# Score banks, row tiles, exponentials and kept outputs in the attention of a fused image and text block

## The chip, the cores and the metric

The kernel runs on all 8 cores of one Trainium2 chip as one launch. Each core computes one of the 8 samples by itself; nothing is exchanged between cores. The time is the device time of the slowest core, in microseconds (us), as the median of several runs.

## What is computed

For each sample, 192 rows of length 512 come from a state-space kernel (exponentials and sines of 64 states), 128 rows of text stand behind them, and the 320 rows pass one transformer block: attention with 32 heads of 16 elements over 8 key and value heads, and a feed-forward part whose weights are rounded to -1, 0, 1 and whose rows are rounded to whole numbers. The attention is what the change touches:

```python
q = (x @ Wq.T).reshape(batch, seq, 32, 16).transpose(0, 2, 1, 3)
k = (x @ Wk.T).reshape(batch, seq, 8, 16)...      # repeated for 4 query heads each
scores = scale * jnp.einsum('bhqd,bhkd->bhqk', q, k)
weights = jax.nn.softmax(scores.astype(jnp.float32), axis=-1)
attn = jnp.einsum('bhqk,bhkd->bhqd', weights, v)
h = h + attn_out @ Wo.T + bo
```

## The kernel before

Each engine has its own program, written out by hand; engines wait for one another by semaphores, and each works strictly in the order of its program. PSUM has 8 banks of 128 x 512 numbers.

The scores are computed twice. First by query rows: for the softmax one needs the largest score of each row. A **row unit** r (0 to 39) computes two tiles of 128 rows x 320 keys, `rows(r)` (L495), and VectorE takes the largest of each row of both tiles in one instruction, `maximum(r)` (L1314). The tiles stand in banks 2 and 3 for even r and 4 and 5 for odd r, so unit r waits for the maxima of unit r - 2 (L511). After five units the maxima of one key head g (0 to 7) are transposed, `transpose_maxima(g)` (L517), turned into shifts by VectorE (L1319) and loaded as two more rows of the query stack by the DMA queue of SyncE.

Then, ten units later (LAG), the scores are computed by keys, with the shift in the same product: a **score unit** n = r - 10 has two heads h, `scores(n, h)` (L535), each 128 keys x 320 queries (two narrow matmuls of 64 keys each where n % 5 is 4). Head 0 has bank 0 and head 1 bank 1; `scores(n, h)` waits for the exponential of unit n - 1 and the same head (L545). ScalarE takes one exponential for each head (L926 to L929).

The exponentials are multiplied with the values, `weighted` (L555), in the units with n % 10 in 6, 7, 8, 9, 0 and 1; nothing of that kind stands in the units with n % 10 in 2 to 5. There the outputs of the pair p of key heads, which ScalarE has copied (L906), are transposed by token (`by_token`, L577, at n % 10 = 3), divided by their sums on VectorE (`normalise`, L1328), turned back (`turn_outputs`, L589, at n % 10 = 5) and copied to `aT` and `aT2` by VectorE, `keep_outputs` (L1343), three copies for each pair. In VectorE's program they stand one unit ahead of the turning back. `transpose_maxima(4)` and `(6)` wait for these copies (L530), and so do the weighted values of the next pair (L562).

The order in one step of TensorE is: head 0's scores, the transpose of maxima where there is one, the rows, head 1's scores, then the spreading of heads and projections in the first units, the weighted values, the work on outputs (L610 to L652). In the first ten row units no scores stand between; there TensorE spreads the rounded parts of queries and keys over partitions (`spread`, L479), ScalarE copies them (L875), and VectorE works on the parts' rests (L1295, L1301) among its maxima (L1312). Ahead of the first exponential ScalarE loads its table. In units 2 to 11 ScalarE also sums parts of the down weights, one 128x512 pass each (L812).

## Time and profile before

| | |
|---|---|
| median of 3 runs | 191.71 us (191.47 to 192.7) |
| the profiled execution | 193.55 us; span of its slowest core (core 6) 191.7 us |
| spans of the 8 cores | 188.2 to 191.7 us |
| mean granted TensorE clock of the cores | 0.939 to 0.993; core 6 0.985 |
| busy on core 6 | TensorE 138.8 us (72%), VectorE 129.1 (67%), ScalarE 125.4 (65%), GpSimd 58.5 (30%) |
| maxima of rows | 40 instructions, 32.7 us |
| exponentials | 80 instructions, 32.7 us |

The span begins at the first instruction of a core and ends with its last. The attention of this core, from the first rows to the last exponential, goes from 71.5 to 142.9 us; the feed-forward part follows. All rows quoted below are of core 6. Matmuls are pipelined, so a row with several matmuls lasts longer than the distance from one to the next. A bracket at the end of a timeline row gives the idle time of that engine just before it and whom it waited for.

### The profile page before, as it was taken

The numbers are of one execution on the slowest core, as the hardware profiler recorded it, in microseconds if no ns is written. First come the engines' busy times: TensorE is split into PE (matmuls) and PEld (weight loads), VectorE is DVE, ScalarE is ACT, GpSimd is POOL, SyncE is SP. The second block draws the span as 40 slices with busy tenths as digits, with TensorE's granted clock in tenths as the row PEclk, the third lists the DMA queues.
The fourth block names the chain that finished last, engine by engine and source line by source line (L and its number), as shares of the span: only waits on it lengthen the run. The fifth ranks groups of instructions, "written<-read, shape, count | busy, mean of one in ns | idle before, by whom it ended". The sixth has DMA issues, their size and how long they took to land.

```text
span 191.7 us, 3671 instructions; the slowest of 8 cores (188.2 to 191.7 us)
## 1 busy us (share of the span) xinstructions
PE 138.8 (72%) x1418; PEld 80.8 (42%) x1418; DVE 129.1 (67%) x269; ACT 125.4 (65%) x251; POOL 58.5 (30%) x68
## 2 busy tenths in 40 slices
PE   0004002723869989969999899899998999899970
PEld 0003002723759967636633533434334444345540
DVE  1999999974335156964566977965674848887730
ACT  3999999992656554476899657666455147688500
POOL 2002099995561800000780097000000422211000
PEclk9999999999999999996999999999999999999997
DMA  6999999994079923034000100000000000000020
GB/s 173 238 316 304 323 368 309 332 318 140 7 238 268 313 77 86 4 86 120 1 6 2 28 3 5 0 1 5 0 0 0 0 3 0 0 0 3 0 109 27
DMA packets 6594, 20.19 MB, mean 105 GB/s; under 512 B 1010, under 2 KB 3570, under 8 KB 4658
## 3 DMA queue, kind: packets, MB, share of 16 engines
q1 hardware_dynamic: 6578, 19.97, 34.1%
q8 instruction: 11, 0.18, 0.5%
q14 instruction: 5, 0.04, 0.1%
HBM read 17.67 MB, written 0.66 MB: 96 GB/s over the span
## 4 chain that ended last, share of the span: by engine, by line
PE 58%; ACT 18%; issue 10%; DVE 6%; POOL 4%; DMA 2%; POOLq 0%; DVEq 0%; ACTq 0%
PE banks L428 6%; PE banks L600 6%; PE banks L445 6%; PE banks L514 6%; PE banks L548 5%; PE banks L570 5%; PE banks L694 3%; PE banks L715 3%; ACT work L781 3%; PE banks L492 3%; PE banks L573 2%; PE banks L552 2%; PE banks L698 2%; POOL work L1052 2%; DMA quantised_weights<-params 2%
## 5 line engine op out<-in xcount | busy, mean ns | idle before, releaser
L1317 DVE TENSOR_REDUCE maxima<-banks 128x2 f32<-128x640 f32 x40 | 32.7, 819 | 11.7 <-PE banks L514 11.3
L929 ACT ACTIVATE raw_weights<-banks 128x320 f32<-128x320 f32 x40 | 15.9, 441 | 9.3 <-PE banks L548 6.1
L929 ACT ACTIVATE work<-banks 128x320 f32<-128x320 f32 x40 | 16.8, 438 | 6.9 <-PE banks L548 4.7
L548 PE MATMUL banks<-work 98*128 98x320 bf16 x64 | 18.9, 311 | 2.2 <-ACT work L929 1.4
L428 PE MATMUL banks<-work 128*32 128x16 f32 x576 | 11.5, 215 | 10.2 <-issue 8.6
L514 PE MATMUL banks<-work 96*128 96x320 bf16 x80 | 18.1, 309 | 0.6 <-ACT work L877 0.5
L293 DVE TENSOR_TENSOR work<-work,banks 128x768 f32<-128x768 f32 x16 | 14.2, 943 | 4.1 <-PE banks L428 4.1
L428 PEld LDWEIGHTS banks<-work 128*32 128x32 f32 x576 | 11.0, 156 | 11.0 <-issue 8.9
L1085 POOL TENSOR_SCALAR quantised_weights<-raw_weights,inverse_weight_scales 128x2048 int16<-128x2048 f32 x4 | 7.8, 1973 | 24.9 <-DMA work<-quantised_weights 24.9
L810 ACT ACTIVATE quantised_weights<-raw_weights 128x2048 bf16<-128x2048 f32 x8 | 15.2, 1916 | 0.0
L694 PE MATMUL banks<-quantised_weights,raw_weights 128*128 128x512 bf16 x64 | 14.6, 379 | 0.6 <-DVE work L1435 0.5
L445 PE MATMUL banks<-quantised_weights,attention_weights 128*128 128x128 f32 (+2 forms) x72 | 14.8, 365 | 0.0
L407 PE MATMUL banks<-constants 128*128 128x128 f32 x8 | 2.0, 438 | 16.2 <-DVE moments L1181 16.2
L548 PEld LDWEIGHTS banks<-work 98*128 98x128 bf16 x64 | 6.1, 98 | 16.3 <-ACT work L929 6.2
L445 PEld LDWEIGHTS banks<-quantised_weights,attention_weights 128*128 128x128 f32 x72 | 12.6, 238 | 0.1
L600 PE MATMUL banks<-attention_weights,raw_weights 128*128 128x512 f32 x24 | 12.0, 609 | 0.0
L1095 POOL TENSOR_SCALAR row_scalars<-row_scalars 128x1 f32<-128x1 f32 x3 | 0.7, 226 | 36.8 <-DVE row_scalars L1388 36.8
L1090 POOL TENSOR_SCALAR quantised_weights<-raw_weights,inverse_weight_scales 128x2048 int16<-128x2048 f32 x4 | 7.8, 1972 | 10.6 <-DVE inverse_weight_scales L1237 10.6
L819 ACT ACTIVATE quantised_weights<-raw_weights 128x512 bf16<-128x512 f32 x16 | 10.0, 628 | 0.6 <-DMA raw_weights<-w_down 0.6
L945 ACT ACTIVATE raw_weights<-banks,row_scalars 128x512 f32<-128x512 f32 x10 | 6.8, 682 | 5.5 <-PE banks L694 4.7
L415 PE MATMUL banks<-constants,work 128*128 128x128 f32 x4 | 1.1, 431 | 12.3 <-DVE work L1251 12.3
L1435 DVE SCALAR_TENSOR_TENSOR work<-banks,row_scalars,raw_weights 128x512 f32<-128x512 f32 x10 | 7.5, 746 | 3.6 <-ACT raw_weights L945 3.3
(236 smaller groups left out, 320.2 us busy)
## 6 DMA issues: line engine op xcount, KB each, us to landing
raw_weights<-w_gate SPq DMA_DIRECT2D x4, 1024.0 KB, 13.2
raw_weights<-w_up SPq DMA_DIRECT2D x4, 1024.0 KB, 25.7
raw_weights<-w_down SPq DMA_DIRECT2D x4, 1024.0 KB, 10.4
quantised_weights<-spreads SPq DMA_DIRECT2D x1, 1152.0 KB, 15.9
attention_weights<-wq SPq DMA_DIRECT2D x1, 1024.0 KB, 19.2
attention_weights<-wo SPq DMA_DIRECT2D x1, 1024.0 KB, 31.5
work<-work SPq DMA_DIRECT2D x12, 80.0 KB, 2.9
out<-raw_weights SPq DMA_DIRECT2D x2, 256.0 KB
```

The source lines that it names most:

```text
L293: return tt(SF[k % RING][u].rearrange("p g (j a q) -> p (g j) a q", j=HJ, a=NP), (cosq, sinq)[u][:, c, :].unsqueeze(2).to_broadcast(shape) ...
L428: ins = mm(kernel_bank(k)[NA * j:NA * j + NA, i, :], SF[k % RING][u][:, i, NA * j:NA * j + NA], T[:, HJ * (CH * k + i) + j, :], start=(u = ...
L445: ins = mm(bank[PROJ[n]][:, tokens], w, xT[:, c, tokens], start=(c == 0), stop=(c == FC - 1))
L514: ins = mm(bank[R0 + 2 * (r % 2) + k][:, 0:SEQ], qsf[p][0:KR, 128 * t:128 * t + 128], ks[0:KR, 2 * p + t // 10, :], start=True, stop=True)
L548: ins = mm(o, ks[0:KR + 2, g, 128 * (u // 2):128 * (u // 2) + 128], qs[g // 2][0:KR + 2, GRP * (g % 2) + 2 * (u % 2) + h, :], start=True, ...
L570: ins = mm(o, vt[:, ch, g, :], pr[p % 2][:, 2 * gp + ch, j, :], start=(ch == 0), stop=False)
L600: return mm(bank[OUTB[t]], a, wo[:, pair, :], start=(pair == 0), stop=(pair == PAIRS - 1))
L694: ins = mm(bank[b[n % 2]], xqT[t % 2][:, c, :], w[:, c, 512 * n:512 * n + 512], start=(c == 0), stop=(c == FC - 1))
L810: A(junk, raw_slot[slot], ACT.Abs, accum_out=acc[:, m, r:r + 1]).then_inc(s_abs, 1)
L819: A(q_piece[2][3][:, cut], raw_slot[piece][:, cut], ACT.Abs, accum_out=acc[:, 2, k:k + 1]).then_inc(s_abs, 1)
L929: A(dst, bank[h][:, 0:SEQ], ACT.Exp).then_inc(s_e, 1)
L1317: v.reduce_max(mx[:, 2 * r:2 * r + 2], ps[:, k:k + 2, 0:SEQ], axis=AX.X).then_inc(s_mr, 1)
```

## The change

PSUM is divided anew: banks 0 to 3 hold scores (0 and 1 for even n, 2 and 3 for odd n), banks 4 and 5 hold the two tiles of a row unit, for all r. A score unit waits for the exponential of unit n - 2. One exponential takes both heads, 128x640. The row tile k of unit r waits for the maximum of tile k of unit r - 1, and VectorE takes the maxima tile by tile, two instructions of 128x320 where there was one of 128x640. In TensorE's order both heads' scores stand at the head of a step, ahead of the transpose of maxima; both row tiles follow while r is under 10, and from r = 10 on the second row tile stands behind the weighted values. The copies of the turned outputs, three for each pair, move from VectorE's program to ScalarE's, at the unit of the turning back behind its exponential, except those of the last pair, which stay where they were.

```diff
-        TOTALS, R0 = 7, 2
+        TOTALS, R0 = 7, 4
...
+        def keep_outputs(copy, eng, p):
+            for half in range(NORMS - 1):
+                cut, turned = slice(CUTS[half], CUTS[half + 1]), bank[OA0 + half]
+                eng.wait_ge(s_to, 2 * p + half + 1)
+                copy(aT[:, p, cut], turned[:, cut]).then_inc(s_an, 1)
+            copy(aT2[:, p, :]..., turned[:, 128:NH]...).then_inc(s_an, 1)
...
-                def rows(r):
+                def rows(r, k):
...
-                    if r >= 2:
-                        pe.wait_ge(s_mr, r - 1)
-                    for k in range(2):
-                        t = 2 * unit + k
-                        ins = mm(bank[R0 + 2 * (r % 2) + k][:, 0:SEQ], ...)
-                    ins.then_inc(s_m, 1)
+                    if r == 0:
+                        pe.wait_ge(s_q1, k + 1)
+                        pe.wait_ge(s_r1, k + 1)
+                    else:
+                        pe.wait_ge(s_mr, 2 * r + k - 1)
+                    t = 2 * unit + k
+                    mm(bank[R0 + k][:, 0:SEQ], ...).then_inc(s_m, 1)
...
-                    if n >= 1:
-                        pe.wait_ge(s_e, 2 * n + h - 1)
-                    o = bank[h][:, 0:SEQ]
+                    if n >= 2 and h == 0:
+                        pe.wait_ge(s_e, n - 1)
+                    o = bank[2 * (n % 2) + h][:, 0:SEQ]
...
                     if 0 <= n < ALL:
                         scores(n, 0)
+                        scores(n, 1)
                     if r > GU and r % GU == 1 and r < ALL + GU:
                         transpose_maxima(r // GU - 1)
                     if r < ALL:
-                        rows(r)
-                    if 0 <= n < ALL:
-                        scores(n, 1)
+                        rows(r, 0)
+                        if r < UNITS:
+                            rows(r, 1)
...
                     for w in at.get(n, ()):
                         weighted(*w)
+                    if UNITS <= r < ALL:
+                        rows(r, 1)
...
-                        for h in range(2):
-                            act.wait_ge(s_sc, 2 * n + h + 1)
-                            A(dst, bank[h][:, 0:SEQ], ACT.Exp).then_inc(s_e, 1)
+                        k = 2 * (n % 2)
+                        act.wait_ge(s_sc, 2 * n + 2)
+                        A(dst, ps[:, k:k + 2, 0:SEQ], ACT.Exp).then_inc(s_e, 1)
...
+                    if n >= UNITS and n % UNITS == BY_TOKEN + TURN_OUT:
+                        keep_outputs(nc.scalar.copy, act, n // UNITS - 1)
...
                 def maximum(r):
-                    dve.wait_ge(s_m, r + 1)
-                    k = R0 + 2 * (r % 2)
-                    v.reduce_max(mx[:, 2 * r:2 * r + 2], ps[:, k:k + 2, 0:SEQ], axis=AX.X).then_inc(s_mr, 1)
+                    for k in range(2):
+                        dve.wait_ge(s_m, 2 * r + k + 1)
+                        v.reduce_max(mx[:, 2 * r + k:2 * r + k + 1], bank[R0 + k][:, 0:SEQ], axis=AX.X).then_inc(s_mr, 1)
```

## Rows read from the trace of the kernel before

**Rows 1.** Table by stage: stretch, length, busy us and instructions by engine, PEclk, DMA.

```profile
86.00:88.00 2.00, 1.29 (x6) 0.74 (x7) 0.54 (x3) 1.21 (x4) 0.00 (x0) 0.76 0.51 138
88.00:90.00 2.00, 2.00 (x9) 1.39 (x8) 0.96 (x3) 1.20 (x3) 0.00 (x0) 0.50 0.48 128
...
96.00:106.00 10.00, 9.62 (x83) 3.54 (x83) 6.71 (x12) 9.80 (x32) 4.02 (x3) 1.00 0.02 4
```

**Rows 2.** Chain that ended last, in order: start us, us, what.

```profile
96.42 0.28 PE banks L514 x2
...
97.75 0.27 PE banks L514 x2
```

**Rows 3.** Page's costliest groups: line, engine, shapes, count, busy us, mean ns.

```profile
L1317 DVE TENSOR_REDUCE maxima<-banks 128x2 f32<-128x640 f32 x40 | 32.7, 819 | 11.7 <-PE banks L514 11.3
...
L929 ACT ACTIVATE work<-banks 128x320 f32<-128x320 f32 x40 | 16.8, 438 | 6.9 <-PE banks L548 4.7
...
L810 ACT ACTIVATE quantised_weights<-raw_weights 128x2048 bf16<-128x2048 f32 x8 | 15.2, 1916 | 0.0
...
L819 ACT ACTIVATE quantised_weights<-raw_weights 128x512 bf16<-128x512 f32 x16 | 10.0, 628 | 0.6 <-DMA raw_weights<-w_down 0.6
```

**Rows 4.** Timelines of TensorE and VectorE, row units 3, 4, 6 and 7.

```profile
75.58 0.44 PE L514 MATMUL banks<-work 96*128 96x320 bf16 x2
...
76.26 0.44 PE L514 MATMUL banks<-work 96*128 96x320 bf16 x2
...
80.43 0.44 PE L514 MATMUL banks<-work 96*128 96x320 bf16 x2
...
76.25 0.49 DVE L1299 SCALAR_TENSOR_TENSOR work<-banks,work 128x320 f32<-128x320 f32 x1 [0.70 <-ACT work L869]
76.66 0.81 DVE L1317 TENSOR_REDUCE maxima<-banks 128x2 f32<-128x640 f32 x1
...
79.90 0.80 DVE L1317 TENSOR_REDUCE maxima<-banks 128x2 f32<-128x640 f32 x1
```

**Rows 5.** Timelines: first rows, rows of unit 12, query part 4, first exponentials.

```profile
71.54 0.45 PE L514 MATMUL banks<-work 96*128 96x320 bf16 x2 [0.51 <-ACT work L877]
...
91.17 0.44 PE L514 MATMUL banks<-work 96*128 96x320 bf16 x2
...
82.87 0.48 DVE L1299 SCALAR_TENSOR_TENSOR work<-banks,quantised_weights 128x320 f32<-128x320 f32 x1
...
91.64 0.82 DVE L1317 TENSOR_REDUCE maxima<-banks 128x2 f32<-128x640 f32 x1 [0.99 <-PE banks L514]
...
85.80 0.77 ACT L929 ACTIVATE work<-banks 128x320 f32<-128x320 f32 x2
```

**Rows 6.** Timelines: last kept copy of pair 1 and the transpose of maxima.

```profile
122.96 0.28 DVE L1350 COPY raw_weights<-banks 128x128 f32<-128x128 f32 x1
...
123.39 0.27 PE L533 MATMUL banks<-constants,maxima 128*10 128x128 f32 x1 [0.60 <-DVE raw_weights L1350]
```

**Rows 7.** Timelines of TensorE and VectorE, n = 11 to 16.

```profile
103.14 0.28 PE L533 MATMUL banks<-constants,maxima 128*10 128x128 f32 x1
...
106.02 0.87 PE L585 MATMUL banks<-constants,attention_weights 128*128 128x128 f32 x6
...
108.46 0.49 PE L594 MATMUL banks<-constants,attention_weights 128*128 128x128 f32 x3
...
109.65 0.35 PE L402 MATMUL banks<-abs_totals,ones 128*128 128x1 f32 x2 [0.56 <-issue]
...
107.80 0.81 DVE L1317 TENSOR_REDUCE maxima<-banks 128x2 f32<-128x640 f32 x1
```

**Rows 8.** Timeline of TensorE, n = 35 and 36.

```profile
136.57 0.44 PE L548 MATMUL banks<-work 98*128 98x320 bf16 x2
...
137.99 0.75 PE L570 MATMUL banks<-raw_weights,work 128*32 128x320 f32 x8
```

More of the change, by code:

```diff
@@ L58 @@
 TURN_OUT = 2
-NORMALISE, KEEP = 0, 1
+NORMALISE = 0
 OUT_TOKENS = (0, 128, SEQ - 128)
@@ L313, in spread_to @@
             return (ks if kind == "k" else qs[0])[0:KR, h, :]
+        def keep_outputs(copy, eng, p):
[3 more added lines that the diff above has]
+                copy(aT[:, p, cut], turned[:, cut]).then_inc(s_an, 1)
+            copy(aT2[:, p, :].rearrange("p (u t) -> p u t", u=2), turned[:, 128:NH].unsqueeze(1).to_broadcast([128, 2, 64])).then_inc(s_an, 1)
         def wait_spread(eng, i):
@@ L493, in spread @@
                     ins.then_inc(s_sp, 1)
-                def rows(r):
+                def rows(r, k):
                     p, unit = divmod(r, UNITS)
-                    if p == 0:
+                    if k:
+                        pass
+                    elif p == 0:
                         wait_spread(pe, 2 + (256 * r + 255) // SEQ)
@@ L505, in rows @@
                         wait_spread(pe, 9 + 2 * p)
-                    if r == 1:
-                        pe.wait_ge(s_q1, 2)
-                        pe.wait_ge(s_r1, 2)
-                    if r >= 2:
-                        pe.wait_ge(s_mr, r - 1)
-                    for k in range(2):
-                        t = 2 * unit + k
-                        ins = mm(bank[R0 + 2 * (r % 2) + k][:, 0:SEQ], qsf[p][0:KR, 128 * t:128 * t + 128], ks[0:KR, 2 * p + t // 10, :], start=True, stop=True)
-                    ins.then_inc(s_m, 1)
+                    if r == 0:
[4 more added lines that the diff above has]
+                    t = 2 * unit + k
+                    mm(bank[R0 + k][:, 0:SEQ], qsf[p][0:KR, 128 * t:128 * t + 128], ks[0:KR, 2 * p + t // 10, :], start=True, stop=True).then_inc(s_m, 1)
                 def transpose_maxima(g):
-                    pe.wait_ge(s_mr, GU * (g + 1))
+                    pe.wait_ge(s_mr, 2 * GU * (g + 1))
                     if g < 2:
@@ L1341, in normalise @@
                            inv_s.unsqueeze(2).to_broadcast([128, n, D]), ALU.mult).then_inc(s_no, 1)
-                def keep_outputs(p, half):
-                    cut, turned = slice(CUTS[half], CUTS[half + 1]), bank[OA0 + half]
-                    dve.wait_ge(s_to, 2 * p + half + 1)
-                    v.tensor_copy(aT[:, p, cut], turned[:, cut]).then_inc(s_an, 1)
-                    if half == NORMS - 2:
-                        v.tensor_copy(aT2[:, p, :].rearrange("p (u t) -> p u t", u=2), turned[:, 128:NH].unsqueeze(1).to_broadcast([128, 2, 64])).then_inc(s_an, 1)
                 for r in range(ALL + 2):
@@ L1364, in _ @@
                         normalise(n // UNITS - 1)
-                    if n >= UNITS and n % UNITS == BY_TOKEN + KEEP:
-                        for half in range(NORMS - 1):
-                            keep_outputs(n // UNITS - 1, half)
                 pieces_left = [(m, r) for m in range(3) for r in range(PIECES)]
@@ L1372, in _ @@
                     normalise(p)
-                    for half in range(NORMS - 1 if p < PAIRS - 1 else 1):
-                        keep_outputs(p, half)
+                dve.wait_ge(s_to, 2 * (PAIRS - 1) + 1)
+                v.tensor_copy(aT[:, PAIRS - 1, 0:128], bank[OA0][:, 0:128]).then_inc(s_an, 1)
                 def center(t):
```

6 lines of the change are left out of this document (3 added, 3 removed).

## The prediction

> **What bounds the kernel now.** I read the table by stage first, then the chain of waits, then the timeline of the attention. Below, r counts row units (two 128-row tiles of scores and their maxima), n = r - 10 counts score units (two heads, exponentials), T(g) is the transpose of the maxima of head group g, and (r, k) is tile k of row unit r. A start +0.14 is the second matmul of a pair.
>
> In 96 to 106 us both TensorE (9.62 of 10 us) and ScalarE (9.80 of 10) look full [rows 1]. The chain says which ends last: it runs through TensorE alone, one unit each 1.33 us (96.42 to 97.75) [rows 2]. So ScalarE and VectorE only keep up, and what they save counts only where TensorE really stands. It stands in few places: ahead of the exponentials (table load), at T(1), T(2), T(4), T(6), and in the short units n = 12 to 16, 22 to 26 and 35 to 36, which hold no weighted values or wait for the kept outputs.
>
> **Prices.** A maximum over two tiles (128x640) takes 0.819 us, one exponential of 128x320 0.438, a ScalarE pass over 128x512 0.628 and one over 128x2048 1.916 [rows 3]. One tile's maximum lies between half of 0.819 (0.41) and the 0.49 us of a 128x320 operation that reads a bank; I take 0.48, and when it is queued the next instruction starts 0.41 after it (76.25 to 76.66) [rows 4]. From the start of the rows' second matmul to its maximum it is 0.33 us (91.17 + 0.14 to 91.64) [rows 5]. From VectorE's end to TensorE it is 0.15 (122.96 + 0.28 to 123.39) [rows 6]. So a tile's loop of matmul, maximum, next matmul is 0.33 + 0.48 + 0.15 = 0.96 us at least. The exponential over both heads lies between 0.71 (0.438 plus 320 elements at 0.84 ns, the slope between 0.628 and 1.916) and twice 0.438 (0.88); the slope between 0.438 and 0.628, nearer in size, gives 0.75, which I take. ScalarE is spared some 0.13 us a unit, 5 us in all, VectorE burdened by 2 x 0.48 - 0.82 = 0.14 a unit, 6 us in all; neither sum is on the path as such.
>
> The Trainium skill ("VectorE: DVE Perf Modes", errata section) says that each instruction pays a fixed latency, so that many small tiles pay it many times, and gives 120 + n cycles from PSUM: 0.46 us for 320 elements, 0.79 for 640, at its 0.96 GHz. The trace agrees within 0.03 us where it has the operation (0.82 for 640); by the page each single maximum would be 0.02 shorter and the sum, as an estimate, 0.1 smaller, +2.0.
>
> The Trainium skill ("ScalarE: Activation LUTs", rules for kernel authors) budgets 0.3 us plus 0.83 ns per element: 0.57 us for 320 elements against the 0.44 of the trace, and 0.83 for 640. By it, as an estimate, the copies at n = 35 would come 0.1 later; the trace decides.
>
> **Part 1, two banks for rows.** Before, unit r waited for the maxima of r - 2, now tile (r, k) waits for (r - 1, k). Until r = 9 both tiles stand together, so TensorE stops for the whole loop.
> - r = 4: VectorE waits for a query part and starts unit 3's maxima only at 76.66, though its rows went at 75.58. Rows of unit 4 went at 76.26 [rows 4]. Now (3, 1) ends at 76.66 + 0.41 + 0.48 = 77.55, (4, 1) starts at 77.70, and the spread behind it at 77.84 where it was 76.70 (the second matmul at 76.40, its 0.30 taken whole): +1.15 (two bounds: +0.9 if a maximum takes 0.41 and the handover 0.05; +1.3 if 0.49 and 0.25).
> - r = 7: unit 6's maxima, behind the shifts, move from 79.90 to 81.05; (6, 1) ends at 81.94, (7, 1) goes at 82.09 where it was 80.57 [rows 4]: +1.5, another 0.35. At r = 8, 9 the maxima fit between; the rest of query part 4 at 82.87, which frees ScalarE's last copies, the table load and the first exponential at 85.80 [rows 5], comes 0.1 less late, since each tile's maximum starts earlier. Sum: 1.15 + 0.35 - 0.1 = +1.4. Nothing covers it: the first exponential waits for this, T(1) for the spread copy behind it, and from there TensorE is full. The shift loads, query stacks and GpSimd's rounding of the up weights move with it, and end well ahead of what waits for them.
> - r = 10 and up: with weighted values between the tiles, (r, 0) is 1.33 us and (r, 1) 1.33 us ahead of its successor, over 0.96, so nothing. In n = 12 to 15 that cover is gone. T(3) is at 103.14, (21, 1) now goes at the end of n = 11, about 104.2; loops of 0.96 give (22, 1) at 105.16, (23, 1) at 106.12 and the turn by token at 106.25 where it was 106.02 [rows 7]. The normalising in VectorE's queue then ends 0.1 to 0.2 later than 107.80. Rows of unit 25 used to go ahead of unit 24's maxima; now (25, 1) waits for both: 107.95 + 0.41 + 0.48 + 0.15 = 108.99, and the turning back, queued behind it on TensorE, starts at 109.1 instead of 108.46 [rows 7]: +0.65. The same pattern stands once more at n = 22 to 25.
>
> **Part 2, kept outputs on ScalarE.** From the turning back at 108.46 to the work at 109.65 [rows 7] it takes 1.19 us with three VectorE copies, the last of 0.28 [rows 6]. On ScalarE I take the same 0.28 (bounds 0.2 and the 0.44 of a 128x320 pass: -0.2 to +0.4 each time). Exponential 15 is over by then; the maxima queued behind the copies are now free, which starts one of them sooner: -0.1. So +0.55 at each of T(4) and T(6). At n = 35 it is otherwise: scores at 136.57, weighted values of n = 36 at 137.99 [rows 8]. The copies now stand behind exponential 35: the second score ends at 137.01, the exponential's successor starts 0.75 - 0.07 later, at 137.69, and three copies of 0.28, each 0.07 under the next, end at 138.4, weighted values at 138.45: +0.45.
>
> **Part 3, four banks for scores, one exponential.** Both scores of a unit go ahead of the transposes of maxima, so each stop there covers one more matmul: 0.27 us at T(1), where the clock is low, and 0.14 at T(2), T(4), T(6). In n = 4 the narrow scores stand together and save TensorE one change of tile form, which I put at one matmul's 0.13 (bounds 0 and 0.27). The exponential over two heads starts 0.14 later and ends about when the second did.
>
> **Sum.** +1.4 (early) + 2 x (0.55 - 0.14) + 0.45 - 0.27 - 0.14 - 0.13 = +2.1 us. The profiled execution (193.55 us, span 191.7) becomes 195.65. It lies 1.84 above the median of the runs; on that median, 191.71 + 2.1 = **193.8 us**, 1.1% more. About 1% (1.9 us) is what a measurement here can tell from no change.
>
> **The clock.** TensorE's granted clock fell to 0.76 in 86 to 88 us and 0.50 in 88 to 90, that is to 1.2 of 2.4 GHz [rows 1], behind the stop at the table load. At those rates these 4 us lost 2 x 0.24 + 2 x 0.50 = 1.5 us of matmuls. The change makes that stop one piece of about 2 us, and adds stops at r = 4 and 7. Bounds: -1.5 if the clock no longer falls on the slowest core, +1.5 if it falls a second time, up to +2.5 if it also stays low for 2 us more.
>
> **Rivals.**
> - *Hidden early wait, +0.7 us, 192.4.* The stop at r = 4 would be taken up ahead of the first exponential, by slack in the copies of spread heads. For: ScalarE idles between them. Against: its last copies wait for query part 4, which hangs on VectorE's queue. Left are 2.1 - 1.4 = +0.7.
> - *The clock, base + 1.5 to 2.5, 195.3 to 196.3.* For: more and longer stops. Against: the stop of 0.51 us ahead of the first rows [rows 5] did not lower it.
> - *Faster, 189.8.* ScalarE is what paces units 2 to 11, with 0.63 us of weight sums beside its exponentials in each. Then a unit gives back 0.17 us (0.88 against 0.71): -1.7; the covered scores and n = 4 give -0.8, the copies cost no more than on VectorE; and with the single-tile loop below the work between rows, 0.6 instead of 0.96 us, part 1 costs 0.6. Together -1.9. It decides itself where TensorE's units fall under 1.33 us. Against: the chain shows no ScalarE in those units; for: 9.80 of 10 us busy.
> - The exponential over two banks could bring nothing (0.88 us); that adds 0.15 at n = 35 and lies inside the base.
>
> **Chances.** Base 0.45, of which six in ten lie over 193.6; hidden early wait 0.20; clock 0.20; faster 0.15. So slower by over 1%: 0.27 + 0.20 = 0.47; within 1%: 0.18 + 0.20 = 0.38; faster by over 1%: 0.15. The range 191.0 to 196.0 leaves out the faster case and the top of the clock case; the base's own range is 193.0 to 194.7.
>
> **What would show it.** Right: TensorE stops of about 1 us waiting for maxima at r = 4 and 0.4 at r = 7; first exponential 1.4 later against the first rows (71.54 to 85.80, 14.3 us, now 15.7 [rows 5]); from T(3) to the work ahead of T(4), 6.5 us (103.14 to 109.65), now 7.0; single maxima 0.48, exponentials 0.75; units with weighted values still 1.33. Wrong: no wait for maxima in rows until r = 9, units shorter than 1.33, another length of low clock, or a gap in the chain at a place not named here.

## The result: 0.85% longer, by an interval of 0.5 to 1.2%

| | before | after |
|---|---|---|
| median of 9 runs each, taken in turns on one chip | 192.34 us | 193.58 us |
| ratio, 95% interval | | 1.0085 [1.0047, 1.0122] |
| the profiled execution, span of its slowest core | 193.55, 191.7 (core 6) | 192.8, 191.0 (core 5) |
| spans of the 8 cores | 188.2 to 191.7 | 189.7 to 191.0 |

The forecast was 193.8 us, in a range of 191.0 to 196.0. Here as everywhere below, disturbed executions are left out of the comparisons.

The two profiled executions by themselves would mislead: the one after is 0.7 us *shorter*. Their slowest cores reach the first matmul of the rows at 68.96 us (after) and at 71.54 (before, [rows 5]), and what lies ahead of it the change does not touch. Among the cores of one execution this start varies from 67.6 to 71.5. I therefore count from the first matmul of the rows, core by core. All but one or two cores of a kernel agree within 0.03 us, as long as TensorE keeps its clock; tenths of a microsecond can then be read off. First the page of the kernel after, core 5 (instructions, line, shapes, count, busy us and mean ns, idle time before them and its releaser):

```profile
L1330 DVE TENSOR_REDUCE maxima<-banks 128x1 f32<-128x320 f32 x80 | 36.6, 487 | 10.6 <-PE banks L523 9.5
L523 PE MATMUL banks<-work 96*128 96x320 bf16 x80 | 23.4, 310 | 3.4 <-DVE maxima L1330 2.4
L940 ACT ACTIVATE raw_weights<-banks 128x640 f32<-128x640 f32 x20 | 14.1, 709 | 10.5 <-PE banks L556 6.8
...
L940 ACT ACTIVATE work<-banks 128x640 f32<-128x640 f32 x20 | 14.1, 706 | 7.0 <-PE banks L556 4.9
```

A single maximum takes 0.487 us, two of them 0.97 where one over two tiles took 0.82 [rows 3]. The exponential over both heads takes 0.71 where two took 0.88. By busy time VectorE has 3.9 us more of maxima (36.6, before 32.7) and ScalarE 4.5 us less of exponentials (28.2, before 32.7). The second line has what is new: 2.4 us in which TensorE, ahead of rows, waits for a maximum. Landmarks of cores whose clock did not fall, in us from the first matmul of the rows; T(g) is the transpose of the maxima of head group g, "w36" the weighted values of unit n = 36:

| | 1st exp | T(1) | T(2) | T(3) | T(4) | T(5) | T(6) | T(7) | w36 | end |
|---|---|---|---|---|---|---|---|---|---|---|
| before | 14.24 | 15.46 | 23.24 | 30.22 | 36.95 | 43.93 | 50.47 | 58.13 | 65.07 | 118.79 |
| after | 15.52 | 16.68 | 24.03 | 31.01 | 38.05 | 45.20 | 52.07 | 59.72 | 66.96 | 120.76 |
| later by, in this stretch | +1.28 | -0.06 | -0.43 | 0 | +0.31 | +0.17 | +0.34 | -0.01 | +0.30 | +0.08 |

The last row adds up to +1.97 us (rounded entries). The end is a core's span, given to 0.1 us, less the start of its rows, so it is good to 0.05 only. Of two cores on which the clock fell, core 6 before ends at 120.16 and core 5 after at 122.04, +1.88. The change costs in five places: ahead of the first exponential, at T(4), between T(4) and T(5), at T(6) and at n = 35; it gives back between T(1) and T(2).

**The early stop.** TensorE's timeline after, core 5, row units 0, 4 and 7, then units n = 11 to 16 and n = 36 (start us, us, what, and in brackets the idle time before it):

```profile
68.96 0.45 PE L523 MATMUL banks<-work 96*128 96x320 bf16 x2 [0.51 <-ACT work L888]
...
74.71 0.62 PE L523 MATMUL banks<-work 96*128 96x320 bf16 x2 [0.86 <-DVE maxima L1330]
...
79.00 0.62 PE L523 MATMUL banks<-work 96*128 96x320 bf16 x2
...
103.15 0.31 PE L523 MATMUL banks<-work 96*128 96x320 bf16 x1 [0.18 <-DVE maxima L1330]
...
104.05 0.31 PE L523 MATMUL banks<-work 96*128 96x320 bf16 x1 [0.17 <-DVE maxima L1330]
...
106.40 0.71 PE L523 MATMUL banks<-work 96*128 96x320 bf16 x2 [0.34 <-DVE maxima L1330]
106.95 0.49 PE L602 MATMUL banks<-constants,attention_weights 128*128 128x128 f32 x3
108.06 0.35 PE L410 MATMUL banks<-abs_totals,ones 128*128 128x1 f32 x2 [0.35 <-issue]
...
109.44 0.44 PE L556 MATMUL banks<-work 98*128 98x320 bf16 x2
109.88 0.31 PE L523 MATMUL banks<-work 96*128 96x320 bf16 x1
...
135.40 0.44 PE L556 MATMUL banks<-work 98*128 98x320 bf16 x2
...
137.18 0.75 PE L578 MATMUL banks<-raw_weights,work 128*32 128x320 f32 x8 [0.74 <-ACT raw_weights L321]
```

VectorE's timeline of the same core has the maxima of units 3 and 24:

```profile
74.08 0.88 DVE L1330 TENSOR_REDUCE maxima<-banks 128x1 f32<-128x320 f32 x2
...
105.86 0.88 DVE L1330 TENSOR_REDUCE maxima<-banks 128x1 f32<-128x320 f32 x2
```

Unit 4 goes 5.75 us behind the first rows (74.71 - 68.96), before 4.72 (76.26 - 71.54, [rows 4, 5]), and stood 0.86 us for a maximum. Its pair lasts 0.62 instead of 0.44: TensorE stops between the two tiles as well. Unit 7 has such a pair too, at 79.00, with no idle time ahead of it. The chain of waits of the same core names the same things (start us, us, what):

```profile
73.67 0.49 DVE work L1312
74.16 0.41 DVE maxima L1330
74.57 0.14 issue
74.71 0.30 PE banks L523
...
102.60 2.04 DVE maxima L1330 x5
...
104.80 0.21 DVE inverse_sums L1351
...
105.52 0.42 DVE attention_weights L1353
105.95 0.81 DVE maxima L1330 x2
106.75 0.05 issue
106.80 0.31 PE banks L523
...
135.87 0.70 ACT raw_weights L940
136.58 0.38 ACT raw_weights L320 x2
136.96 0.18 ACT raw_weights L321
```

VectorE starts the maximum of (3, 0) at 74.08 and ends it 0.49 us later, at 74.57; the rows of (4, 0) go 0.14 us behind that end, at 74.71. In 102.60 to 106.75 the chain leaves TensorE for VectorE: five maxima, four instructions of normalising, two maxima. In the kernel before, core 6, the chain of this stretch has no VectorE. It runs through ScalarE, exponentials and sums of down weights, from 101.10 to 105.33, and from there through TensorE to T(4):

```profile
104.38 0.61 ACT quantised_weights L819 x2
104.99 0.34 ACT raw_weights L929
...
105.38 0.31 PE banks L548
```

At n = 35 the chain after runs through ScalarE: the exponential, then the three copies.

### The profile page after: what moved, and what is told of

Read it like the earlier page. It is cut to its first block, busy times and chain, and to the rows that moved or that the text cites. A ratio compares the mean times of both kernels' runs of the same rounds, so it can differ in the third digit from the quotient of the medians.

```text
span 191.0 us, 3673 instructions; the slowest of 8 cores (189.7 to 191.0 us)
## 1 busy us (share of the span) xinstructions
PE 137.0 (72%) x1418; PEld 79.3 (42%) x1418; DVE 130.7 (68%) x300; ACT 123.0 (64%) x220; POOL 58.5 (31%) x68
## 4 chain that ended last, share of the span: by engine, by line
PE 47%; ACT 17%; DVE 12%; issue 9%; DMA 6%; POOL 6%; POOLq 0%; DVEq 0%; ACTq 0%
PE banks L523 6%; PE banks L608 6%; PE banks L578 6%; DMA raw_weights<-w_down 5%; DVE maxima L1330 4%; PE banks L436 4%; PE banks L556 3%; PE banks L581 3%; PE banks L705 3%; PE banks L726 3%; ACT work L792 3%; PE banks L500 2%; POOL quantised_weights L1082 2%; PE banks L709 2%; PE banks L453 2%
## 5 line engine op out<-in xcount | busy, mean ns | idle before, releaser
L1330 DVE TENSOR_REDUCE maxima<-banks 128x1 f32<-128x320 f32 x80 | 36.6, 487 | 10.6 <-PE banks L523 9.5
L523 PE MATMUL banks<-work 96*128 96x320 bf16 x80 | 23.4, 310 | 3.4 <-DVE maxima L1330 2.4
L940 ACT ACTIVATE raw_weights<-banks 128x640 f32<-128x640 f32 x20 | 14.1, 709 | 10.5 <-PE banks L556 6.8
L940 ACT ACTIVATE work<-banks 128x640 f32<-128x640 f32 x20 | 14.1, 706 | 7.0 <-PE banks L556 4.9
L523 PEld LDWEIGHTS banks<-work 96*128 96x128 bf16 x80 | 7.5, 98 | 20.4 <-DVE maxima L1330 11.6
L556 PE MATMUL banks<-work 98*128 98x320 bf16 x64 | 14.3, 305 | 0.0
L453 PE MATMUL banks<-quantised_weights,attention_weights 128*128 128x128 f32 (+2 forms) x72 | 13.3, 335 | 0.0
L453 PEld LDWEIGHTS banks<-quantised_weights,attention_weights 128*128 128x128 f32 x72 | 11.1, 209 | 0.2
## 6 DMA issues: line engine op xcount, KB each, us to landing
quantised_weights<-spreads SPq DMA_DIRECT2D x1, 1152.0 KB, 17.5
```

Source lines behind the costliest of these rows:

```text
L453: ins = mm(bank[PROJ[n]][:, tokens], w, xT[:, c, tokens], start=(c == 0), stop=(c == FC - 1))
L523: mm(bank[R0 + k][:, 0:SEQ], qsf[p][0:KR, 128 * t:128 * t + 128], ks[0:KR, 2 * p + t // 10, :], start=True, stop=True).then_inc(s_m, 1)
L556: ins = mm(o, ks[0:KR + 2, g, 128 * (u // 2):128 * (u // 2) + 128], qs[g // 2][0:KR + 2, GRP * (g % 2) + 2 * (u % 2) + h, :], start=True, ...
L940: A(dst, ps[:, k:k + 2, 0:SEQ], ACT.Exp).then_inc(s_e, 1)
L1330: v.reduce_max(mx[:, 2 * r + k:2 * r + k + 1], bank[R0 + k][:, 0:SEQ], axis=AX.X).then_inc(s_mr, 1)
```

## The experiments

Each kernel is the changed one with the edit shown, unless another is named. Ratios are against the kernel before, measured in turns with it on one chip.

### Where the early 1.3 us comes from: banks, or the split of the maximum

**Two pairs of banks until the first scores.** In row units 0 to 9 the four banks of scores are nearly unused.

```diff
+        def row_bank(r):
+            return 2 + 2 * (r % 2) if r < UNITS else R0
...
-                        pe.wait_ge(s_mr, 2 * r + k - 1)
+                        pe.wait_ge(s_mr, 2 * r + k - 3)      # for 2 <= r < 10
...
+                    if n == 1 and h == 0:
+                        pe.wait_ge(s_mr, 2 * (UNITS - 1))
```

> The changed kernel, but row units 0 to 9 keep two pairs of banks (2 and 3 for even units, 4 and 5 for odd ones, as before the change); maxima are still taken tile by tile. Theory (a tile waits for the maximum of the unit just before it): the wait of 0.86 us ahead of row unit 4 and the one in unit 7 go, the distance from the first rows to the first exponential falls from 15.5 us to 14.2 to 14.4 (14.26 before the change), and the kernel is 1.2 us faster than the changed one, within 0.5 us of the one before the change. Rival (taking maxima in two instructions loads VectorE's queue by 0.14 us a unit, 1.4 us over ten units): the distance stays at 15.4 to 15.6 us and the time with it.

Ratio 0.9954 [0.9881, 1.0027]; first exponential at 14.17, T(1) at 15.33, end 119.40 on the cores that kept the clock. The whole early 1.3 us is gone, with the maxima still taken tile by tile, so it came from the banks alone. In the groups of instructions of 66 to 86 us, of the slowest core after and then here, the wait for maxima ahead of rows disappears:

```profile
L523 PE MATMUL banks<-work 96*128 96x320 bf16 x23 | 6.0, 308 | 1.6 <-DVE maxima L1330 0.9 <-ACT work L888 0.5
```

```profile
L528 PE MATMUL banks<-work 96*128 96x320 bf16 x25 | 5.9, 300 | 0.7 <-ACT work L895 0.5
```

What is left against before is 119.40 - 118.79 = 0.6 us. At T(3) this kernel is 0.56 us ahead of before (29.66 against 30.22); behind T(3) it loses 1.1 us.

**One pair of banks, one maximum.** The reverse, in row units 0 to 9:

```diff
+                    if r < UNITS:
+                        dve.wait_ge(s_m, 2 * r + 2)
+                        v.reduce_max(mx[:, 2*r:2*r+2], ps[:, R0:R0+2, 0:SEQ], axis=AX.X)
+                        return
```

> The changed kernel, still with one pair of banks, but in row units 0 to 9 one instruction takes the maxima of both tiles, as before the change. Theory (the banks): the distance from the first rows to the first exponential stays at 15.3 to 15.8 us, since both tiles now wait for 0.33 + 0.82 + 0.15 us, and the time is that of the changed kernel within 0.3 us. Rival (two instructions for one in VectorE's queue): the distance falls to 14.3 us and the time by 1.2 us.

Ratio 1.0096 [1.0051, 1.0140]; first exponential at 16.50, 1.0 us later than after, and end 122.06, 1.3 later. The theory, that it is the banks, gave 15.3 to 15.8 and a time within 0.3 us of the changed kernel: the sign held, both sizes were too small, since I had let the loop cost less than it does. At w36 the kernel is 0.96 us later than after (67.92); the 0.3 us more at the end are an idle time of VectorE ahead of its last instruction, on every core, which is not explained. Its groups of 66 to 86 us:

```profile
L1334 DVE TENSOR_REDUCE maxima<-banks 128x2 f32<-128x640 f32 x10 | 8.2, 821 | 4.0 <-PE banks L527 4.0
...
L527 PE MATMUL banks<-work 96*128 96x320 bf16 x21 | 4.6, 298 | 3.1 <-ACT work L892 2.1 <-DVE maxima L1334 0.9
```

A loop is here 0.14 (second matmul behind the first) + 0.33 + 0.82 + 0.15 = 1.44 us a unit, for one tile 0.33 + 0.48 + 0.15 = 0.96. Tile by tile, one tile is computed while the other is reduced, so a unit takes 0.96 us instead of 1.44. Splitting the maximum costs 0.15 us of VectorE a unit and is worth 1.0 us here: with the large maximum the rows of unit 4 go 0.5 us later than after, those of unit 7 0.9 and the first exponential 1.0. The Trainium skill ("VectorE: DVE Perf Modes", the errata section) says of the latency of SBUF that it stands between instructions, so that a single large tile pays it once and many small ones each time. The maxima here read PSUM, and as to VectorE's busy time the trace shows the same (0.97 against 0.82); for the end of the kernel this run goes the other way, since the large maximum holds both banks.

### Where the time behind T(3) goes

**Kept outputs back on VectorE.**

```diff
-                    if n >= UNITS and n % UNITS == BY_TOKEN + TURN_OUT:
-                        keep_outputs(nc.scalar.copy, act, n // UNITS - 1)
...
+                    if n >= UNITS and n % UNITS == BY_TOKEN + 1:
+                        keep_outputs(v.tensor_copy, dve, n // UNITS - 1)
...
+                    if p == 2:
+                        keep_outputs(v.tensor_copy, dve, p)
```

> The changed kernel with the copies of turned outputs back on VectorE, at their old places in its program. Theory (the copies cost about the same on either engine at T(4) and T(6), and only at n = 35 do they stand behind an exponential): from the turning back of n = 35 to the weighted values of n = 36, 1.51 us in the changed kernel, it takes 1.2; at T(4) and T(6) VectorE again stands still until the turning back, so the rows behind them come up to 0.3 us later; in all -0.3 to +0.4 us against the changed kernel. Rival (ScalarE's copies behind its exponentials are what T(4) and T(6) wait for): each of the two comes 0.4 us sooner, -1.1 us in all.

Ratio 1.0028 [0.9967, 1.0089]; end 120.81, after 120.76. From T(7) to w36 it takes 6.87 us (after 7.24, before 6.94): -0.37, the copies no longer stand behind exponential 35. But T(3) to T(4) takes 7.10 (after 7.04), T(4) to T(5) 7.24 (7.15), T(5) to T(6) 6.94 (6.87) and T(6) to T(7) 7.86 (7.65). I put that down to the copies, which now hold VectorE in those stretches; no run parts it from other causes. As a whole the move to ScalarE is worth nothing: in the first places it helps by 0.4 us together, in the last it costs 0.37 us.

**Outputs turned back ahead of the second row tile.**

```diff
-                    if UNITS <= r < ALL:
-                        rows(r, 1)
                     if n >= UNITS and n % UNITS == BY_TOKEN:
                         by_token(n // UNITS - 1)
                     if n >= UNITS and n % UNITS == BY_TOKEN + TURN_OUT:
                         turn_outputs(n // UNITS - 1)
+                    if UNITS <= r < ALL:
+                        rows(r, 1)
```

> The changed kernel with the second row tile of units n = 13, 15, 23, 25 placed behind the turn by token and the turning back in TensorE's program, instead of ahead of them. Theory (the loop of one tile and its maximum holds up what is queued behind it on TensorE): the turning back no longer waits for the maximum of (24, 1); from T(3) to the work ahead of T(4), 6.82 us in the changed kernel and 6.51 before, it takes 6.3 to 6.6, and the same from T(5) to T(6); 0.4 to 0.8 us faster than the changed kernel in all. Rival (the loop is the pace of the stretch whatever stands in it, and the tiles only wait later): 6.7 to 6.9 us and no gain.

Ratio 1.0018 [0.9949, 1.0086]; T(3) to T(4) 7.24 and T(5) to T(6) 7.07, 0.2 us *longer* each, where I had expected 6.3 to 6.6. Timelines of TensorE and VectorE, core 1 of this kernel:

```profile
104.79 0.31 PE L523 MATMUL banks<-work 96*128 96x320 bf16 x1 [0.88 <-DVE maxima L1330]
104.93 0.49 PE L602 MATMUL banks<-constants,attention_weights 128*128 128x128 f32 x3
...
102.78 0.49 DVE L1330 TENSOR_REDUCE maxima<-banks 128x1 f32<-128x320 f32 x1 [0.60 <-PE banks L523]
103.19 0.20 DVE L1351 RECIPROCAL inverse_sums<-banks 128x8 f32<-128x8 f32 x1
...
104.25 0.88 DVE L1330 TENSOR_REDUCE maxima<-banks 128x1 f32<-128x320 f32 x2
```

The turn by token of n = 13 also went ahead of its row tile, so that VectorE stood 0.60 us for the tile, and the normalising queued behind that maximum began 4.17 us behind T(3) (103.19 - 99.02 on core 1) where it was 3.56 (104.80 - 101.24, core 5 after). The edit moved only the second tile of unit 25. The first, (25, 0), still stands ahead of the turning back, and it now waits 0.88 us for the maximum of (24, 0), so the turning back came 0.2 later. This run therefore does not refute the theory that the turning back is late because it stands behind rows that wait: it left (25, 0) where it was, and its move at n = 13 made VectorE's queue later. The kernel with three mends below moves the turning back alone, ahead of both tiles, and settles it.

**Short maxima.** This tests the loop of rows and maxima itself. In r = 22 to 25 and 32 to 35 the maximum reads 32 of the 320 columns; the other columns are left out of it.

```diff
+                        cols = TXT // 4 if r % UNITS in (2, 3, 4, 5) and r >= 2 * UNITS else SEQ
-                        ... bank[R0 + k][:, 0:SEQ], axis=AX.X)
+                        ... bank[R0 + k][:, 0:cols], axis=AX.X)
```

> The changed kernel, but in row units 22 to 25 and 32 to 35 the maxima read only 32 of the 320 scores of a row, so the rest of their work is left out. Theory (the loop of one tile's matmul, maximum and next matmul holds TensorE in these units): each of those maxima takes 0.18 us instead of 0.49, the waits of 0.17, 0.18 and 0.34 us ahead of the second tiles go, and from T(3) to T(4), 7.04 us in the changed kernel, it takes 6.2 to 6.6; from T(5) to T(6), 6.87, it takes 6.0 to 6.4. Rival (ScalarE's copies and the normalising set the length of the stretch): both within 0.15 us of the changed kernel.

T(3) to T(4) falls to 6.23 us and T(5) to T(6) to 6.06 (after 7.04 and 6.87) on cores 1, 4 and 7, which kept their clock, and the end to 119.1; a ratio of times there is not. So in these two stretches the maxima are on the path: with 16 of 80 of them short, 1.6 us go. That is more than the 0.65 us that the change had added there, and short maxima relieve VectorE's queue as well as the loop; this run by itself does not part the two. TensorE's timeline, core 1, has the rows of unit 25 as a pair without a stop, and the turning back right behind it, where after has 106.40 0.71 and 0.34 us of idle time:

```profile
103.75 0.45 PE L523 MATMUL banks<-work 96*128 96x320 bf16 x2
104.04 0.49 PE L602 MATMUL banks<-constants,attention_weights 128*128 128x128 f32 x3
```

### Is one exponential for both heads worth anything

```diff
-                        act.wait_ge(s_sc, 2 * n + 2)
-                        A(dst, ps[:, k:k + 2, 0:SEQ], ACT.Exp).then_inc(s_e, 1)
+                        for h in range(2):
+                            act.wait_ge(s_sc, 2 * n + h + 1)
+                            ins = A(dst_h, bank[k + h][:, 0:SEQ], ACT.Exp)
+                        ins.then_inc(s_e, 1)
```

> The changed kernel, with its banks and its order, but two exponentials of one head each in a unit instead of one over both. Theory (ScalarE is not on the path; its saving is worth something only where a copy stands behind an exponential): from the first rows to the last exponentials within 0.3 us of the changed kernel, units with weighted values 1.33 us, the weighted values of n = 36 at most 0.2 us later. Rival (ScalarE paces units 2 to 11 and the merged exponential pays there, 0.17 us a unit): T(1) to T(4) 1 to 1.7 us longer.

Ratio 1.0066 [1.0007, 1.0124]; T(1) to T(7) as after within 0.06 us, w36 at 66.79 (after 66.96), end 120.50 to 120.61 on the seven cores that kept the clock (after 120.76). Two exponentials keep ScalarE busy for 30.8 us in all, the merged one for 28.2; these 2.6 us buy nothing, and w36 comes 0.17 later with the merged one, because it starts only after the second head's score. In the groups of this kernel:

```profile
L941 ACT ACTIVATE raw_weights<-banks 128x320 f32<-128x320 f32 x40 | 15.4, 444 | 9.2 <-PE banks L556 6.1 <-PE banks L560 3.1
L941 ACT ACTIVATE work<-banks 128x320 f32<-128x320 f32 x40 | 15.4, 444 | 6.8 <-PE banks L556 4.8 <-PE banks L560 2.0
```

ScalarE waits 16.0 us for TensorE's scores here and 17.5 in the page after: it waits, whichever form it has. This also bears on the rival that ScalarE paces units 2 to 11: T(2) to T(3) is 6.98 us in all of these kernels, and T(3) to T(4) is 7.04 in both. It says so of four banks of scores only; the merged exponential was not tried with one bank for each head, as before.

### A version with the three places mended

**Early double banks, the turning back ahead of its unit's rows, the last pair's copies on VectorE.** The expectations call this kernel e10. The first edit is that of the first experiment; the others are (the turning back is taken out at its old place, and so are ScalarE's copies of the pair of n = 35):

```diff
+                    if n >= UNITS and n % UNITS == BY_TOKEN + TURN_OUT:
+                        turn_outputs(n // UNITS - 1)
                     if r < ALL:
                         rows(r, 0)
...
+                    if p == 2:
+                        keep_outputs(v.tensor_copy, dve, p)
```

> The changed kernel with three mends: row units 0 to 9 with two pairs of banks; the turning back ahead of the rows of its unit in TensorE's program, so that it does not queue behind maxima; the copies at n = 35 on VectorE again. Theory: from the first rows to the first exponential 14.2 us (15.5), T(3) to T(4) 6.5 to 6.7 (7.04), T(5) to T(6) 6.3 to 6.5 (6.87), T(7) to the weighted values of n = 36 6.9 (7.24); from the first rows to the end, at full clock, 120.76 - 1.4 - 0.4 - 0.4 - 0.35 = 118.2 us against 118.8 before the change, 0.6 us faster than before it. Rival (the turning back moves ahead but T(4) then waits for the maxima or the copies all the same): T(3) to T(4) stays at 7.0, the end at 118.9 or later, no gain over the kernel before.

Ratio 0.9939 [0.9850, 1.0028]; first exponential 14.17, T(3) to T(4) 6.42 us, T(5) to T(6) 6.25, T(7) to w36 6.87, end 118.16, which is 0.6 us ahead of before on cores that kept the clock. At w36 it is 1.06 us ahead (64.01 against 65.07); 0.4 us are lost again in the feed-forward part, which is not explained. TensorE's timeline, core 6: the turning back goes first and no longer stands behind a row tile that waits for its maximum.

```profile
104.82 0.55 PE L609 MATMUL banks<-constants,attention_weights 128*128 128x128 f32 x3
105.33 0.71 PE L528 MATMUL banks<-work 96*128 96x320 bf16 x2
106.37 0.35 PE L414 MATMUL banks<-abs_totals,ones 128*128 128x1 f32 x2
```

It goes 4.66 us behind T(3), after 5.71, although the normalising begins 3.56 us behind T(3) in both. So what made the turning back late in the changed kernel was its place on TensorE behind row tiles that wait for maxima, as the prediction had it, and moving it takes 0.62 us out of each of the two stretches (early double banks alone leave them at 7.04 and 6.87).

**The clock.** From T(1) to T(2) the kernels so far had cores of two kinds. In the profiled execution before it was 7.8 us on three cores and 9.1 to 10.3 on five, after 7.35 on core 3 and 8.6 to 9.0 on seven, with the mends 7.35 on four and 8.5 to 10.1 on four. Stretches of core 6 of the kernel just shown (stretch, length, busy us with instructions of TensorE, weight loads, VectorE, ScalarE, GpSimd, then the granted clock, DMA share, GB/s):

```profile
80.00:84.00 4.00, 2.23 (x13) 1.40 (x12) 2.04 (x6) 3.56 (x7) 0.00 (x0) 0.83 0.49 125
84.00:88.00 4.00, 4.00 (x19) 3.07 (x18) 1.86 (x5) 1.73 (x4) 0.07 (x1) 0.50 0.31 83
```

TensorE is busy for 2.23 of 4 us around the table load, and then the clock stands at 0.50, 1.2 of 2.4 GHz, for four more. Core 0 of the same execution has the same stop of 1.66 us ahead of T(1) and is busy for 2.22 of these 4 us, and its clock stays at 1.00:

```profile
80.00:84.00 4.00, 2.22 (x16) 1.42 (x15) 2.14 (x7) 3.58 (x7) 0.00 (x0) 1.00 0.48 124
```

The kernels of the experiments above are alike: from T(1) to T(2) the clock fell on three cores with early double banks, four with one early maximum, three with the copies on VectorE, four with outputs first and one with two exponentials. So the number of cores, five or seven, belongs to the execution as much as to the kernel. To take the stop away I put matmuls there whose output nobody reads:

```diff
+                    if n == 1:
+                        pe.wait_ge(s_mr, 2 * (UNITS - 1))
+                        keep_clock(bank[2], 7)
                     if 0 <= n < ALL:
                         scores(n, 0)
```

> The kernel of e10 with seven 128x128 matmuls, whose result nobody reads, in the stop of TensorE ahead of T(1). Theory (the clock falls because TensorE stands there, on some cores of some runs, and that costs 1.3 to 2.3 us between T(1) and T(2)): T(1) to T(2) is 7.3 to 7.5 us on all cores, the granted clock 1.0 in that stretch on all of them, T(1) at most 0.2 us later; the slowest core is 1.3 to 1.7 us faster than that of e10. Rival (the clock falls for another reason, or the filling delays T(1) as much as it saves): some cores still take 8.6 us or more, or T(1) comes 1 us later.

The expectations call this one e11. Ratio 0.9799 [0.9731, 0.9866], faster than the kernel before, and by its ratio (1.0085) than the one after. T(1) to T(2) takes 7.35 us on all eight cores, and T(1) is not later (15.33). The slowest core of the profiled execution has a span of 186.9 us, with the mends alone 188.6. TensorE's timeline, core 5 (one keep_clock matmul of 128 x 128 single-precision numbers is two instructions), and in the fence behind it two stretches of core 6 of this kernel:

```profile
81.93 1.72 PE L419 MATMUL banks<-constants 128*128 128x128 f32 x14
83.49 0.44 PE L563 MATMUL banks<-work 98*128 98x320 bf16 x2
84.02 0.27 PE L546 MATMUL banks<-constants,maxima 128*10 128x128 f32 x1
```

```profile
80.00:84.00 4.00, 3.78 (x30) 2.94 (x29) 2.14 (x6) 3.69 (x6) 0.00 (x0) 1.00 0.48 123
84.00:88.00 4.00, 4.00 (x36) 3.37 (x36) 2.47 (x6) 3.30 (x8) 0.82 (x1) 1.00 0.23 63
```

TensorE does 36 matmuls in the second stretch where core 6 of the kernel without them did 19 (the stretches lie 0.7 us apart, counted from the first rows).

**The kernel before, with the same filling** (six such matmuls into bank 4, behind the maxima of row unit 9):

```diff
+                    if n == 1:
+                        pe.wait_ge(s_mr, UNITS)
+                        keep_clock(bank[4], 6)
```

> The kernel before the change, with six 128x128 matmuls whose result nobody reads in TensorE's stop ahead of T(1). Theory (the fall of the clock is the same cost in both kernels, and filling the stop takes it away in either): T(1) to T(2) is 7.8 us on all cores, where it was 9.1 to 10.3 on five of eight, the end 118.8 to 119.0 us from the first rows on all cores, and the time 1 to 2 us under the kernel before. Rival (the filling works only with the four banks of scores, since with one bank a head the stop is broken up anyway): some cores still take over 9 us.

T(1) to T(2) is 7.78 us on all eight cores and the end 118.81 to 119.02, where before had five cores at 120.16 to 121.33. There is no ratio, since one execution alone can be compared: 190.73 us, where the kernel before took 192.41 to 193.22. So the larger part of the 2% comes from the clock, and would come to the kernel before as well: at the landmarks the mends are worth 118.8 - 118.1 = 0.7 us, the clock 1.1 us or more on each core where it fell.

**Filling and mends, with two exponentials again:**

> The kernel of e11 with two exponentials a unit instead of one over both heads. Theory (the merged exponential brings nothing): from the first rows to the end 117.9 to 118.2 us, as e11 (118.1), no interval apart from it. Rival (it brings 0.13 us a unit wherever ScalarE is near full): 0.5 us or more later than e11.

End 117.85 to 118.11 on the eight cores, where one exponential has 118.08 to 118.33; a ratio is missing for the same reason. With the other waits gone the merged exponential costs about 0.2 us in all, 0.06 or 0.07 each at T(4), T(6) and n = 35.

## Where the prediction held and where it did not

| step | forecast, us | measured | |
|---|---|---|---|
| single maximum | 0.48 | 0.487 | held |
| exponential over both heads | 0.75 (0.71 to 0.88) | 0.706 to 0.709 | lower bound |
| maximum's end to TensorE | 0.15 | 0.05 to 0.06, or 0.14 to 0.15 | too large where it counted |
| first exponential | +1.4 | +1.28 | 0.12 too large |
| T(1), T(2) and n = 4 | -0.27 - 0.14 - 0.13 | -0.06 - 0.43 | the sum near, the parts not |
| T(3) to T(4) | +0.55 - 0.14 | +0.31 | 0.1 too large |
| T(4) to T(5) | 0 | +0.17 | missed |
| T(5) to T(6) | +0.55 - 0.14 | +0.34 | 0.1 too large |
| T(7) to w36, with n = 35 | +0.45 | +0.30 | n = 35 by itself +0.36 |
| behind w36 | 0 | +0.08 | not explained |
| sum | +2.1 | +1.97 | |

**The number.** That 193.8 lies so near the 193.58 measured is in part luck. It was built on 191.71, the median of three executions of the kernel before; the nine in turns with the change have 192.34, and on those +2.1 gives 194.4. The medians differ by 1.24 us, the ratio gives 1.6 us, the landmarks 1.97. The ratio's interval, 0.9 to 2.3 us, takes in both +1.97 and the +2.1 forecast, and could not have told them apart; the landmarks do. In the sum, too, steps that were too large by 0.1 each and two that were missed (T(2) and T(4) to T(5)) partly cancel.

**What bounds the kernel.** "ScalarE and VectorE only keep up" held where weighted values stand between the tiles: 4.5 us less of exponentials, 3.9 us more of maxima, and those units still take 1.33 us. It did not hold as widely as it was put. The chain of the kernel before lies in ScalarE from 101.10 to 105.33, that is in units 10 to 12, which rows 2 do not reach.

**The handover.** I had 0.15 us from every maximum to the next matmul, taken from the copy ahead of T(4). It is that for the first tile of units 4, 7, 9 and 10, where TensorE's program also waits for something else ahead of the tile (a spread copy, or the query stack). Where the maximum is all that it waits for, it is 0.05 to 0.06: the maxima of unit 24 start at 105.86, the first ends 0.48 later at 106.34, and (25, 0) goes at 106.40. The loop of one tile is then 0.90 us and not 0.96: (21, 1), (22, 1) and (23, 1) go at 102.25, 103.15 and 104.05.

**The early stop** held by mechanism and place. With double banks it is gone; that the split did it instead of the bank is refuted by the two early experiments, and the hidden early wait (192.4) by the first exponential itself, 1.28 later. The size was 0.1 too large by the handover: the chain has 0.14 us behind the first maximum of unit 3, but only 0.05 behind the second (74.08 + 0.88 to 75.01). So (4, 1) starts 6.05 us behind the first rows (75.01 - 68.96), before 4.86, which is +1.19 where 1.30 was forecast, and the spread behind it +1.07 where 1.15 was. At unit 7 the spread is +1.32 where +1.50 was forecast, and there is no idle time of 0.4 us ahead of its rows; what stands there is 0.17 us between its two tiles.

**T(1), T(2) and n = 4.** Against the first exponential the projection of n = 2 comes 0.26 us sooner than before, near the 0.27 of T(1), though on cores whose clock was full, where I had priced such a matmul at 0.14. At n = 4 another 0.22 are gained, inside my bounds of 0 to 0.27. The 0.14 at T(2) did not come. The tile ahead of it and T(2) itself now wait for maxima, in n = 5, which has neither weighted values nor projections. The prediction had the maxima cost nothing from r = 10 on until n = 12. Core 3 after, then core 3 before:

```profile
92.97 0.27 PE L541 MATMUL banks<-constants,maxima 128*10 128x128 f32 x1 [0.36 <-DVE maxima L1330]
```

```profile
93.46 0.27 PE L533 MATMUL banks<-constants,maxima 128*10 128x128 f32 x1 [0.56 <-ACT work L882]
```

**T(4) and T(6)** were mis-sized by the same term. I had (22, 1) and (23, 1) in loops of 0.96 where they are 0.90, and unit 24's maxima so start 4.62 us behind T(3) (105.86 - 101.24) instead of 4.81. From there to (25, 1) I put 0.41 + 0.48 + 0.15 = 1.04; it is 106.80 - 105.86 = 0.94. So the turning back moves by 0.39 instead of 0.65: 5.71 us behind T(3) (106.95 - 101.24 on core 5), before 5.32 (108.46 - 103.14, [rows 7]). Against that, the part from there to the work at L410 shrinks only by 0.08 (1.11 us; before 1.19), where the covered score and the earlier maximum were to give 0.24. From T(3) to that work it takes 6.82 us, where 7.0 was forecast. The mechanism held: the maxima are on the path there (short ones take 7.04 to 6.23), and the turning back is late because it is queued behind (25, 1) (moved ahead of both tiles, 6.42).

**n = 35.** From its scores to the weighted values of n = 36 it takes 1.78 us (135.40 to 137.18) where it was 1.42 (136.57 to 137.99, [rows 8]), +0.36 where +0.45 was forecast. The stretch T(7) to w36 shows less, +0.30, since T(7) now has both scores of its unit ahead of it, and not one. From the exponential's start to its successor's I put 0.75 - 0.07 = 0.68; in ScalarE's timeline the exponential starts at 135.87 and the copies at 136.47, 0.60 behind it. The three copies last until 137.13, 0.66 instead of 0.70.

**T(4) to T(5)** I had not costed. In the timeline after, the score pair at 109.44 is over at 109.44 + 0.13 + 0.14 = 109.71, and the row tile goes at 109.88, 0.17 us later, the 0.17 of this stretch. Its maximum stands on VectorE behind the shifts of the group just transposed, and before it the rows had a second pair of banks. This reading was not tested by a run; the mended kernel still has 7.16 there.

**The clock.** I gave 0.20 to a clock that costs 1.5 to 2.5 us more. In the profiled executions it fell on seven cores instead of five, but cost no more where it did (1.3 to 1.7 us; before 1.3 to 2.5), and one fallen core can be enough to set the time of either kernel, so the metric saw little of it. Why it falls on one core and not on the next with the same program is open. Had it fallen on no core, the time would be at least 1.3 us lower, which is what the lower bound of the range allowed for.

**Faster, 189.8** assumed that ScalarE paces units 2 to 11. T(2) to T(3) is 6.98 us before and after, with one exponential or two, so in units 6 to 9 the 9.80 of 10 us busy [rows 1] were an engine that keeps pace with another full one. But the sentence that the chain shows no ScalarE in those units was wrong for units 10 and 11, where the chain of the kernel before runs through it. What became free there was used up by the loop of rows and maxima; how much of it the merged exponential gave and how much the four banks, no run shows.

**The fixed part of an exponential.** The budget that the Trainium skill gives ("ScalarE: Activation LUTs", rules for kernel authors), 0.3 us plus 0.83 ns per element, is for an instruction whose bias is a pointer operand. By it, as an estimate, the exponential over 640 elements takes 0.83 us; the trace has 0.706. From 0.444 for 320 and 0.706 for 640 elements come 0.82 ns per element, as the page has it, and 0.18 us that are fixed. The measurement decides, and with the 0.3 us the copies at n = 35 would have come out still later than I forecast.

## What to carry to other kernels

Where an engine hands tiles to another through few buffers, write down the loop (produce, handover, consume, handover) and compare it with what stands between two tiles in each stage: here 0.9 to 1.0 us a tile was nothing beside 1.33 us of other work; where that work was missing it cost 1.3 us ahead of the first exponential, and buffers that another stage did not yet use took that away. Ask also what is queued behind a tile that waits: moving one group of matmuls ahead of it gave 0.62 us twice. Saving busy time on an engine that waits for the bound one (2.6 us of exponentials) gave nothing here, though it was 98% busy in one stretch before; look for the stretch where the chain of waits runs through it. Look at the granted clock of every core behind each stop of TensorE, since the slowest core sets the time: 1.7 us of matmuls that nobody reads gave some 1.4% (0.9799 after 0.9939; the two intervals overlap a little).

## What the runs showed of the hardware

- With one program on eight cores, in one execution, TensorE's clock fell from 2.4 to 1.2 GHz behind the same stop on some cores and not on others: before on five of eight, after on seven, in five of the experiments on one to four, with the mends on four, and with the stop filled on none (three kernels, 24 cores). Where it fell it cost 1.1 to 2.7 us.
- Without such a fall most cores agree within 0.03 us over 50 us, on different chips as well (T(3) at 29.66 in three kernels that share the early part). One profile then tells apart tenths of a microsecond that nine runs of each kernel can't.
- TensorE's row tile followed the end of a maximum after 0.05 to 0.06 us where it waited for that alone (unit 25, the second tiles of units 4, 22 and 23), and after 0.14 to 0.15 us where its program had a second wait ahead of it (the first tiles of units 4, 7, 9 and 10).
- A copy of 128 x 128 numbers out of PSUM took ScalarE 0.26 to 0.30 us and VectorE 0.28 [rows 6].
